# Keys and values by five fp32r matmuls of full 128 rows, and layer 1's in one stretch between tables and experts

**Profile.** One profiled execution on the slowest core, in us unless ns is written; L12 is line 12 of the kernel. 1 busy time (PEld: TensorE's weight loads), 2 busy tenths in 40 slices (PEclk: granted clock), 3 DMA queues, 4 the chain that ended last, 5 costly groups with the idle time before them and its releaser, 6 DMA issues.

```text
span 1405.4 us, 35043 instructions
## 1 busy us (share of the span) xinstructions
PE 1303.9 (93%) x8422; PEld 1142.9 (81%) x8423; DVE 1041.2 (74%) x3857; ACT 817.2 (58%) x3092; POOL 557.7 (40%) x586
## 2 busy tenths in 40 slices
PE   7988999999976999999999899999998749999997
PEld 2777999999863588888888798888887639999996
DVE  0367999999995266666666699999999856666664
ACT  0337777777861366666654577777777624444442
POOL 2211344444554144444444123443435623544444
PEclk9999999999986699999999999999999879999999
DMA  4201122213454045444442011212234414544444
GB/s 122 61 8 43 50 77 77 77 60 106 147 166 130 23 71 79 76 76 74 73 82 56 19 48 64 77 59 76 77 118 143 132 62 74 80 76 78 80 73 53
DMA packets 97885, 109.84 MB, mean 78 GB/s; under 512 B 11760, under 2 KB 88816, under 8 KB 97776
## 3 DMA queue, kind: packets, MB, share of 16 engines
q1 hardware_dynamic: 71184, 72.63, 17.3%
q0 software_dynamic: 26592, 35.93, 15.3%
HBM read 61.00 MB, written 47.51 MB: 77 GB/s over the span
## 4 chain that ended last, share of the span: by engine, by line
PE 54%; DVE 29%; issue 7%; POOL 3%; DMA 3%; ACT 2%; POOLq 0%; SPq 0%; DVEq 0%; ACTq 0%
PE SC L550 8%; PE SC L552 8%; PE SC L551 8%; DVE EX L973 7%; PE PT L696 4%; DVE nmx L929 4%; PE SC L502 3%; DVE PTl L919 3%; PE SC L542 3%; PE MB L550 2%; PE MB L551 2%; PE MB L552 2%; DVE xn L1025 2%; POOL rstd L1336 2%; DMA x_between<-yt,spot 2%
## 5 line engine op out<-in xcount | busy, mean ns | idle before, releaser
L783 ACT ACTIVATE EX<-SC,nmx 128x77 f32<-128x77 f32 x1024 | 319.4, 346 | 53.5 <-DVE nmx L929 53.3
L783 ACT ACTIVATION_READ_ACCUMULATOR EX<-SC,nmx 128x1 f32 x1024 | 233.2, 228 | 0.0
L550 PE MATMUL YB<-VW,PTh 128*128 128x256 f32 x640 | 201.6, 315 | 3.8 <-DVE PTl L919 1.6
L551 PE MATMUL YB<-VW,PTh 128*128 128x256 f32 x640 | 184.8, 289 | 0.0
L552 PE MATMUL YB<-VW,PTl 128*128 128x256 f32 x640 | 184.5, 288 | 0.0
L1389 POOL DMA_INDIRECT out<-yt,spot x71 | 110.1, 1550 | 150.1 <-DMA out<-yt,spot 89.7
L1389 POOL DMA_INDIRECT x_between<-yt,spot x71 | 110.1, 1550 | 143.0 <-DMA x_between<-yt,spot 103.6
L1344 POOL DMA_INDIRECT expert_rows_in<-xn,slot x128 | 139.7, 1091 | 65.7 <-DVE xn L1083 36.7
L771 ACT ACTIVATE PTh<-PT 128x512 fp32r<-128x512 f32 (+1 forms) x192 | 102.7, 545 | 88.9 <-PE PT L566 88.9
L1336 POOL TENSOR_TENSOR rstd<-vre,neghalf 128x1 f32<-128x1 f32 x64 | 35.1, 549 | 291.0 <-DVE vre L1073 291.0
L550 PE MATMUL SC<-A,xTh 128*128 128x462 f32 (+1 forms) x384 | 141.4, 368 | 6.7 <-DVE xTl L1045 4.7
(11 more groups left out here) (221 smaller groups left out, 3626.0 us busy)
## 6 DMA issues: line engine op xcount, KB each, us to landing
xgt<-expert_rows_in SPq DMA_DIRECT2D x142, 132.0 KB, 2.5
Wraw<-in_up SPq DMA_DIRECT2D x16, 512.0 KB, 4.8
Wraw<-in_dn SPq DMA_DIRECT2D x16, 512.0 KB, 5.7
xin<-in_x SPq DMA_DIRECT2D x32, 128.0 KB, 2.1
xr<-in_x SPq DMA_DIRECT2D x32, 128.0 KB, 2.4
x_between<-x SPq DMA_DIRECT2D x32, 128.0 KB, 2.4
xin<-x_between SPq DMA_DIRECT2D x32, 128.0 KB, 2.1
xr<-x_between SPq DMA_DIRECT2D x32, 128.0 KB, 2.4
```

What stands on the lines that cost most here:

```text
L550: mm(ps, hi_w, hi_m, start=first, stop=False)
L551: mm(ps, hi_w, lo_m, start=False, stop=False)
L783: m = f(EX[:, q, h * NKEY:(h + 1) * NKEY], SC[g][:, k:k + NKEY], ACT.Exp, bias=nmx[:, q, h:h + 1], accum_out=esum[:, q, h:h + 1])
```

**Timings so far.**

- median of 3 runs: 1403.43 us
- the profiled execution's own time: 1407.18 us
- its span in the trace: 1405.4 us
- mean granted TensorE clock: 0.958
- TensorE matmul busy: 1303.9 us (93%)
- VectorE busy: 1041.2 us (74%)
- ScalarE busy: 817.2 us (58%)
- GpSimd busy: 557.7 us (40%)
- VectorE subtract `W<-Wraw,W`, 128x1408, fp32r out: 1.60 us
- granted clock in 441 to 450 us, 458 to 475 us, 482 to 490 us: 0.50, 0.50, 0.96

**Computes.**

```
# x: (4, 1024, 256), ctx: (4, 77, 192), Wk and Wv: (192, 1024)
k = ctx @ Wk                       # 16 heads of 64
v = ctx @ Wv
q = layernorm(x) @ Wq
probs = softmax(q k^T / sqrt(64))
x = x + tanh(g) * ((probs v) @ Wo + bo)
# experts: top 2 of 8 for each row, dim 256, hidden 512
x = x + tanh(g) * moe(layernorm(x))
# layer 1 the same, with its own weights, over the same ctx
```

**Modification.** The context and the key and value weights are loaded raw and split into a high fp32r part (ScalarE's copy) and a low one (VectorE's subtract). The context's last 64 rows and the weights' last 64 rows are loaded twice, into both halves of the partitions: the weights' tile `k2` (or `v2`) holds the high part in one half and the low part in the other, and the context's holds the same part in both. So a result is three matmuls over the first 128 rows and two over the ends, all with 128 rows and 308 columns, in the place of two fp32 products. Layer 1's 16 results all stand behind the tables' second matmul and ahead of the experts; its copies out of PSUM are shared by ScalarE and VectorE, as layer 0's were. `split3` is moved up unchanged.

```diff
@@ -137,7 +138,9 @@
         c_load, c_set, c_ones = sem("const_loaded"), sem("const_set"), sem("const_made")
         p_set, p_st = sem("pads_set"), sem("pads_stored")
         c_tanh, c_bias = sem("tanh_done"), sem("bias_scaled")
-        pw_k, pw_v, pw_q, pw_o = sem("wk_loaded"), sem("wv_loaded"), sem("wq_loaded"), sem("wo_loaded")
+        pw_c, pw_k, pw_k2, pw_v2, pw_v = (sem(f"{n}_loaded") for n in ("ctx", "wk", "wk_end", "wv_end", "wv"))
+        pw_q, pw_o = sem("wq_loaded"), sem("wo_loaded")
+        kv_hi, kv_lo = sem("kv_inputs_hi"), sem("kv_inputs_lo")
         z_set, kz_d = sem("v_zeroed"), sem("k_placed")
         kv_mm, kv_act, kv_dve = sem("kv_mm"), sem("kv_read_by_act"), sem("kv_read_by_dve")
...
@@ -172,15 +175,37 @@
         KTZ = [[], []]
         KTZ[0] = [sb(f"KTZ{k}", [P, PAIRS, 2, NKEY], F32, early) for k in range(2)]
         sb("ahead_w", [P, past - 2 * KZ], F32, early)
-        w2 = sb("w2", [P, H * HD], F32, early)
-        wv_sb = [sb("wv_sb", [P, H * HD], F32, early)[:], w2[DC - P:P]]
-        wk_sb = [sb("wk_sb", [P, H * HD], F32, early)[:], w2[0:DC - P]]
-        sb("ahead_q", [P, v_at + PAIRS * BK - past - 3 * H * HD], F32, early)
+        sb("ahead_q", [P, v_at + PAIRS * BK - past], F32, early)
         wqT_sb = sb("wqT_sb", [P, PAIRS, D], F32, early)
-        ctx0 = sb("ctx0", [P, BK], F32, early)
-        ctx1 = sb("ctx1", [P, BK], F32, early)
         early.close()
-        ctx_k, ctx_v = [ctx0[:], ctx1[0:DC - P]], [ctx0[:], ctx1[DC - P:P]]
+
+        def raw_and_made(name, shape, on):
+
+            one = ExitStack()
+            raw = sb(f"{name}_raw", shape, F32, one)
+            one.close()
+            return raw, sb(f"{name}_made", shape, F32R, on)
+
+        WK = [P, H * HD]
+        early = ExitStack()
+        sb("ahead_l", [P, past], F32, early)
+        v1_raw, v1_lo = raw_and_made("v1", WK, early)
+        v2_raw, v2 = raw_and_made("v2", WK, early)
+        sb("ahead_k1", [P, v_at - past - 2 * H * HD], F32, early)
+        k1_raw, k1_lo = raw_and_made("k1", WK, early)
+        k1_hi = sb("k1_hi", WK, F32R, early)
+        sb("ahead_h", [P, B * 2 * NCH * D + CTX_OVER + 4 * RW - v_at - 2 * H * HD], F32, early)
+        k2_raw, k2 = raw_and_made("k2", WK, early)
+        v1_hi = sb("v1_hi", WK, F32R, early)
+        ends_hi = sb("ends_hi", WK, F32R, early)
+        c_raw, c_lo = raw_and_made("c", [P, 2, BK], early)
+        early.close()
+        early = ExitStack()
+        sb("ahead_c", [P, v_at + PAIRS * BK + PAIRS * D], F32, early)
+        c_hi = sb("c_hi", [P, 2, BK], F32R, early)
+        early.close()
+        upper, lower = slice(0, DC - P), slice(DC - P, P)
+
         early = ExitStack()
         sb("ahead_z", [P, past], F32, early)
@@ -347,19 +372,11 @@
 
         def kv_read(eng, l, i):
 
-            if l == 0:
-                eng.wait_ge((kv_act, kv_dve)[i % 2], i // 2 + 1)
-            else:
-                eng.wait_ge(kv_act, KV // 2 + i + 1)
-
-
-
-        KV_RANKS, KV_COUNTS, KV_SPREAD = 3, 6, 12
-        KV_IN = {-1: (12, 13), 1: (14,), 2: (15,)}
+            eng.wait_ge((kv_act, kv_dve)[i % 2], l * KV // 2 + i // 2 + 1)
 
         def kv_bank(l, i):
 
-            return (MB, SC[2])[i % 2] if l == 1 and i >= KV_SPREAD else KV_BANKS[i % len(KV_BANKS)]
+            return KV_BANKS[i % len(KV_BANKS)]
 
         def kv_place(i):
 
@@ -383,13 +400,15 @@
         def _(sp):
             def weights_of(l):
 
-                yield ctx0[:], ctxT[0:P, :], pw_k
-                yield wk_sb[0], wk[l][0:P, :], pw_k
-                yield ctx_k[1], ctxT[P:DC, :], pw_k
-                yield wk_sb[1], wk[l][P:DC, :], pw_k
-                yield wv_sb[0], wv[l][0:P, :], pw_v
-                yield ctx_v[1], ctxT[P:DC, :], pw_v
-                yield wv_sb[1], wv[l][P:DC, :], pw_v
+                yield c_raw[:, 0], ctxT[0:P, :], pw_c
+                yield c_raw[upper, 1], ctxT[P:DC, :], pw_c
+                yield c_raw[lower, 1], ctxT[P:DC, :], pw_c
+                yield k1_raw[:], wk[l][0:P, :], pw_k
+                yield k2_raw[upper], wk[l][P:DC, :], pw_k2
+                yield k2_raw[lower], wk[l][P:DC, :], pw_k2
+                yield v1_raw[:], wv[l][0:P, :], pw_v
+                yield v2_raw[upper], wv[l][P:DC, :], pw_v2
+                yield v2_raw[lower], wv[l][P:DC, :], pw_v2
                 yield wqT_sb[:], wqT[l].rearrange("(j p) d -> p j d", p=P), pw_q
 
@@ -485,25 +504,31 @@
             mm, turn = nc.tensor.matmul, nc.tensor.transpose
 
             for l in range(LAYERS):
-                def keys_and_values(l, lo, hi):
-
-                    for i in range(lo, hi):
+                def split3(ps, hi_w, lo_w, hi_m, lo_m, first, last):
+
+                    mm(ps, hi_w, hi_m, start=first, stop=False)
+                    mm(ps, hi_w, lo_m, start=False, stop=False)
+                    return mm(ps, lo_w, hi_m, start=False, stop=last)
+
+                def keys_and_values(l):
+
+                    for i in range(KV):
                         if i == 0:
-                            pe.wait_ge(pw_k, 64 * (l + 1))
+                            pe.wait_ge(kv_lo, LOWS * l + 4)
                         if i == PAIRS:
-                            pe.wait_ge(pw_v, 48 * (l + 1))
-                        for k in range(i):
-                            if kv_bank(l, k) is kv_bank(l, i) and not any(
-                                    kv_bank(l, n) is kv_bank(l, i) for n in range(k + 1, i)):
-                                kv_read(pe, l, k)
-                        w, c = (wk_sb, ctx_k) if i < PAIRS else (wv_sb, ctx_v)
+                            pe.wait_ge(kv_lo, LOWS * (l + 1))
+                        if i >= len(KV_BANKS):
+                            kv_read(pe, l, i - len(KV_BANKS))
                         cols = slice(i % PAIRS * P, (i % PAIRS + 1) * P)
-                        for k in range(2):
-                            m = mm(kv_bank(l, i)[:, 0:BK], w[k][:, cols], c[k], start=(k == 0), stop=(k == 1))
+                        hi, lo, ends = (k1_hi, k1_lo, k2) if i < PAIRS else (v1_hi, v1_lo, v2)
+                        ps = kv_bank(l, i)[:, 0:BK]
+                        split3(ps, hi[:, cols], lo[:, cols], c_hi[:, 0], c_lo[:, 0], True, False)
+                        mm(ps, ends[:, cols], c_hi[:, 1], start=False, stop=False)
+                        m = mm(ps, ends[:, cols], c_lo[:, 1], start=False, stop=True)
                         m.then_inc(kv_mm, 1)
 
                 if l == 0:
-                    keys_and_values(l, 0, KV)
+                    keys_and_values(l)
                 L0 = l * PREP
 
                 pe.wait_ge(pw_q, 16 * (l + 1))
...
@@ -589,8 +608,6 @@
                         return (t.i + t.c // 4) // 2
 
                     scores(0)
-                    if l == 0 and isinstance(s.i, int) and s.c == NT + 4:
-                        keys_and_values(1, 0, KV_RANKS)
                     t = s.at(-5)
                     if t.exists(NT):
                         pe.wait_ge(ra_d, t.done(RA0[l], RA[l]))
@@ -654,13 +671,14 @@
                 pe.wait_ge(ra_d, RA0[l] + RA[l] * NT)
                 pe.wait_ge(xlo_d, T0 + NT)
                 mm(XB[:, 0:E], one_b[:], msum[:, NT % 2, :], start=True, stop=True).then_inc(cnt_d, 1)
-                if l == 0:
-                    keys_and_values(1, KV_RANKS, KV_COUNTS)
                 pe.wait_ge(tab_d, TAB * l + 22)
                 mm(XB[:, E:E + 3 * MT], ones[:], diag[:].rearrange("p k t -> p (k t)"), start=True, stop=True).then_inc(all_d, 1)
                 if l == 0:
-                    keys_and_values(1, KV_COUNTS, KV_SPREAD)
+                    keys_and_values(1)
                 end_phase(pe)
+                if l == 0:
+                    for i in (KV - 2, KV - 1):
+                        kv_read(pe, 1, i)
                 pe.wait_ge(wlo_v, E * (l + 1))
                 pe.wait_ge(wlo_p, E * (l + 1))
                 M0 = l * MT
@@ -685,9 +703,6 @@
                         for c in range(KC):
                             m = turn(XBS[t.slot(2)][:, c * P:(c + 1) * P], xgt[:, t.slot(4), c * P:(c + 1) * P], ident[:])
                         m.then_inc(m_t, 1)
-                    if l == 0 and isinstance(j.i, int):
-                        for i in KV_IN.get(j.c, ()):
-                            keys_and_values(1, i, i + 1)
                     t = j.at(-1)
                     if t.exists(MT):
                         pe.wait_ge(m_h if l == 0 else m_act, t.done(M0))
@@ -709,8 +724,6 @@
                     t = j.at(-2)
                     if t.exists(MT):
                         e = expert_of(t)
-                        if l == 0 and isinstance(t.i, int) and t.c < 2:
-                            kv_read(pe, 1, KV - 2 + t.c)
                         pe.wait_ge(m_hlo, t.done(M0))
                         wait(pe, m_y, t.done(M0, less=2))
                         q = t.slot(2)
@@ -727,6 +740,16 @@
         @block.scalar
         def _(act):
```

(55 more changed lines are left out.)

**After the run.** Faster: a run takes 2.9% less time than it did.

The kernel after takes 1363.62 us (median of 4 runs, 1361.69 to 1365.57) against 1404.12 us (4 runs): ratio 0.9714, 95% interval 0.9692 to 0.9735, so 40.5 us less. 1367 us had been forecast.

What follows compares the result with a forecast made beforehand. TensorE was taken to bound layer 0's start and the stretch between the layers. Savings of 23 us in layer 0 and 15 in the middle sum to 38, less 2 for waits: 36, so 1367 us, range 1353 to 1384.

Steps and rivals of the forecast that it cites:

- The bound: Layer 0's start and the stretch between the layers: TensorE bounds both, and also paces the experts, so the gain passes through.
- The clock comes up with dense 128-row work in some 4 us: Both stretches: TensorE leaves the lower clock in some 4 us, as with the first KTZ products; if so, 1367 us.
- 0.14 and 0.26 us an fp32r matmul, 13.5 us for sixteen results: Both stretches: matmuls of 308 columns every 0.14 us at full clock, 0.26 at the lower; sixteen results about 13.5 us.
- That wait: Layer 0: reads that wait for the later constants lose 2 us.
- Preparation moves the start to about 12: Layer 0: added weight loads and high and low parts move TensorE's start from 7.7 to about 12 us.
- Layer 0 saves 23 us net: Layer 0: KTZ products begin near 28 and not 51.08, 23 us saved; some 2 more if they start at full clock.
- The middle saves 15 us: Between the layers: products end near 467, experts uninterrupted, against 474.8 plus 8: some 15 us saved.
- the price of the last four results: Kernel before, at the experts: the last four results delay them by about 8 us more.
- The reason for the products' price: Keys and values of both layers: five fp32r matmuls take 0.7 to 1.35 us a result against 2.65.
- A clock that stays low leaves 1378 us: Both stretches, if the clock stays low: 16 plus 9 us remain saved, 1378 us; no separate chance given.
- Nothing interrupts the experts: Between the layers: counting matmul near 441, tables end near 449, products end near 467, then the experts run uninterrupted.

**Why the prediction was right.**

The change cuts layer 0's sixteen keys and values from 42.4 to 14.4 us and the middle (from layer 0's last logits to the experts' first down product) by 12.7 us, and takes 1363.62 us against 1404.12. **The main cause is TensorE's lower clock and what kept it there: before, each product over 128 rows was followed by one over 64 rows.** The kernel before with nothing changed but the order of its own fp32 products, three over 128 rows and then three over 64, took 1367.13 us, ratio 0.9728 (0.9697 to 0.9759) against the change's 0.9714 (0.9692 to 0.9735). The change with its last two matmuls of each result over 64 rows again, which leaves part of the result out, took 1400.07 us. So what counts in the change is that all matmuls have 128 rows; fp32r and the place together brought nothing beyond the reordering that these intervals show. With the reordered fp32 products in the change's place the kernel took 1370.91 us, ratio 0.9776 (0.9732 to 0.982): against that one the fp32r products may be worth a little, as the intervals only just touch. They take 14.0 us for sixteen between the layers and not 20.0, but TensorE waits 4.1 us for their low parts first.

Point by point:

- *The bound.* TensorE was said to bound the start, the middle and the experts behind it. The gain at each mark (26.2 us at layer 0's first scores, 41.2 at the experts' first down product) was still there at the end, 45.4 us between the spans.
- *The clock comes up with dense 128-row work in some 4 us.* It did: 3.5 us after the first matmul in layer 0, 6 us in the middle. The prediction took this from the `KTZ` products of the kernel before, where 16 records took 4.47 us and 16 later ones 2.10. Its words name the 128 rows, but it didn't say why the old products, just as dense, had stayed at the lower clock. Their number type and their 308 columns were not the obstacle: two fp32 products of full rows for each result brought the clock up too, in 5.5 us (1380.61 us in all). And once up it stayed: with sixty bf16 matmuls on a tile of ones ahead of layer 0's keys the old products, in the old order, took 0.71 us each and not 1.32, and the kernel 1380.59 us.
- *0.14 and 0.26 us an fp32r matmul, 13.5 us for sixteen results.* The distances were 0.14 and 0.26 us; the sixteen took 14.4 us, 1.1 of them a wait for a bank whose reader waited for constants. That wait had been allowed for with 2 us.
- *Preparation moves the start to about 12.* It was 13.00, against 7.68.
- *Layer 0 saves 23 us net.* It saved 22.6 up to `KTZ` and 26.2 up to the first scores: the first `KTZ` products at full clock gave 2.1 and later steps of the setup the rest.
- *The middle saves 15 us.* It saved 12.7. The products' end was forecast well: 30.3 us after the last logits (467 against 436.7), and they ended 29.7 us after them, the experts following at 30.6. What was too large is the price of the last four results, which were to delay the experts by 8 us. They did take 7.8 us of TensorE, but without them it waits 3.0 us in their place, most of it for ScalarE, and the first down product gained only 5.3 us. Layer 0 gave 3 us more than forecast and the middle 2 us less, together 38.9 us against 38: that these two cancel is luck.
- *The reason for the products' price.* The prediction set 0.7 to 1.35 us for a result of five fp32r matmuls against 2.65 us and gave no reason for the 2.65. The change of row count is missing from it: 2.65 us was two products at the lower clock, 1.03 us each, and 0.29 us for each change. At full clock with full rows the two fp32 products take 1.04 us, against 0.70 for the five fp32r ones. The sum came out because both prices were taken from rows.
- *A clock that stays low leaves 1378 us.* No run had full rows and a clock that stayed low, so this price wasn't seen. Where the clock did stay low, with the changes of row count back, each change cost 0.29 us on top, and the kernel took 1400.07 us.
- *Nothing interrupts the experts.* The counting matmul did move up by 8.9 us (from 12.9 to 4.0 us after the last logits), but the place is no gain in itself: alone, with the old products, it made the kernel 1.0083 (1.0052 to 1.0114) times as slow, and with the reordered products it gave 1370.91 us against 1367.13, no difference that the intervals show. What the tables gain, the products pay behind them. With the fp32r products themselves the old place wasn't tried.

On the cost of a change the Trainium skill, "TensorEngine Tiling (Array Packing)", section "Key Properties", says that changing the tiling mode drains TensorE. The traces agree as far as a change has a price, if the step from `128*128` to `64*128` in the rows is such a change: 0.29 us at the lower clock, 0.19 us at full clock (0.71 less 0.52).

How the changes of row count keep the clock down isn't shown, only that in these traces they do when it is down, with a change at every product or two changes in five matmuls, and don't pull it down when it is up.

**What to carry to other kernels.**

Where TensorE is busy but at the lower clock, look at the row counts of neighbouring matmuls before changing the number type: put products of the same row count together, or fill them up to 128 rows; a reordering gave 36.6 us here for no added work. Check by the distance between two starts that the clock did come up: in the same order it took 3.3 us in one trace and some 9 us in another. Where TensorE waits for a first load anyway, matmuls on a tile that is already there, here one of ones, bring the clock up for what follows (23.8 us here). Moving a group of products off a wait gained nothing here, as nothing else filled the wait that it left.

**What the runs showed of the hardware.**

- The granted clock in the profile's rows can't be trusted at the start of an execution in these traces. The kernel before shows 1.00 while its products take 1.32 us; the same products take 1.32 us at 0.50 between the layers and 0.71 us when TensorE was warm. Busy time by stretch, before, with the granted clock as the third number from the end:

```profile
8.00:50.00 42.00, 42.00 (x64) 15.67 (x63) 3.88 (x9) 3.40 (x9) 4.46 (x2) 1.00 0.23 61
...
458.00:475.00 17.00, 16.45 (x27) 6.46 (x27) 2.52 (x7) 2.66 (x7) 0.00 (x0) 0.50 0.09 24
```

- The share of busy weight loads goes with the changes of row count and not with the clock: 15.67 us in 42 us of busy matmuls at the lower clock, and 5.82 us in 14 us for the same products at full clock (with the sixty matmuls ahead). Of the 1.32 us between two starts the loads of a product take 0.50, and no load runs in the other 0.82. In the first 4 us of the fp32r products after the change both are busy the whole time. So the distance between two starts tells the clock.
- TensorE was busy without a gap in its matmul records for 42 us and stayed at the lower clock; the same work in an order with fewer changes of row count brought it up in 3.3 us in one trace and in some 9 us in another. A record's end is modelled, so the 0.29 us of a change need not show as a gap.
